# Scaling the query exponentials of a graph layer on VectorE alone

### What is the reference?

```python
q = jax.nn.softmax(q, axis=-2) * SCALE      # over the 32 channels of a head
k = jax.nn.softmax(k, axis=-1)              # over all nodes
context = jnp.einsum('bhdn,bhen->bhde', k, v)
out = jnp.einsum('bhde,bhdn->bhen', context, q)
out = out.transpose(0, 3, 1, 2).reshape(b, n, HIDDEN)
out = rmsnorm(out @ w_out + b_out, g_out)
...
x = x + gnn(xn, ...) + mix(xn)
x = x + ffn(layernorm(x))
```

### What was edited?

VectorE multiplies all 16 heads of a block by their reciprocals in one instruction, where it multiplied 4, at the same place in its list. GpSimd's multiply of 12 heads is gone, and its four gathers stand in a row. One semaphore is left where there were two.

```diff
@@ GpSimd, second sweep @@
             def step_b(s):
-                gather_b(s, (0, 1))
-                t = s - 1
-                if t.within(NB):
-                    n, k = rows_of(t), t.ring(2)
-                    wait(pool, q_sums, 2 * t.n + 2)
-                    qv = q_e[0:n, k].rearrange("p (h d) -> p h d", d=DH)[:, 0:12]
-                    g.tensor_tensor(qv, qv, q_inv[0:n, k, 0:12].unsqueeze(2).to_broadcast([n, 12, DH]), ALU.mult).then_inc(q_scaled, 1)
-                gather_b(s, (2, 3))
+                gather_b(s, (0, 1, 2, 3))
@@ VectorE, second sweep @@
                 if b.within(NB):
                     n, k = rows_of(b), b.ring(2)
                     wait(dve, q_sums, 2 * b.n + 2)
-                    qv = q_e[0:n, k].rearrange("p (h d) -> p h d", d=DH)[:, 12:16]
-                    v.tensor_tensor(qv, qv, q_inv[0:n, k, 12:16].unsqueeze(2).to_broadcast([n, 4, DH]), ALU.mult).then_inc(q_last, 1)
+                    qv = q_e[0:n, k].rearrange("p (h d) -> p h d", d=DH)
+                    v.tensor_tensor(qv, qv, q_inv[0:n, k].unsqueeze(2).to_broadcast([n, 16, DH]), ALU.mult).then_inc(q_scaled, 1)
@@ TensorE, second sweep @@
                     wait(pe, q_scaled, b.n + 1)
-                    wait(pe, q_last, b.n + 1)
                     wait(pe, qt_ready, b.n)
```

More of the change, by code:

```diff
@@ L410, in graph_layer @@
         q_scaled = sem("q_scaled")
-        q_last = sem("q_last")
         idx_ready = sem("idx_ready")
```

### What does the profiler show before the change?

The page is one execution under the profiler, slowest core; times in us unless marked ns, Lnnn a source line. Parts: engine busy times, 40 slices in busy tenths (PEclk is TensorE's granted clock), DMA queues, the critical chain, the costliest instruction groups (busy, mean ns, idle before and its releaser), DMA issues.

```text
span 2831.3 us, 71977 instructions
## 1 busy us (share of the span) xinstructions
PE 2563.6 (91%) x18109; PEld 1938.0 (68%) x18109; DVE 2224.6 (79%) x7581; ACT 1544.4 (55%) x4197; POOL 1818.7 (64%) x1496
## 2 busy tenths in 40 slices
PE   5599999999989999999999813899999999999997
PEld 1477777777768888888888612566666666666665
DVE  8488888888769999999999876666676676766763
ACT  0477777777738888888888810332332332322321
POOL 1366666666678888888888512456656656656562
PEclk7699999999999999999999955999999999999999
DMA  9866666666589999999999602233223223223231
GB/s 287 104 186 192 196 187 191 189 194 186 162 192 258 249 256 252 255 254 255 254 252 257 183 20 35 58 70 80 73 71 80 75 71 79 76 71 78 74 77 41
DMA packets 322340, 433.14 MB, mean 153 GB/s; under 512 B 165517, under 2 KB 243662, under 8 KB 322142
## 3 DMA queue, kind: packets, MB, share of 16 engines
q1 hardware_dynamic: 190270, 290.12, 34.2%
q0 software_dynamic: 106624, 128.86, 23.4%
q10 hardware_dynamic: 25376, 13.31, 2.4%
HBM read 251.42 MB, written 155.23 MB: 144 GB/s over the span
## 4 chain that ended last, share of the span: by engine, by line
PE 60%; DVE 14%; issue 10%; POOL 5%; DMA 5%; ACT 4%; DVEq 1%; POOLq 0%; ACTq 0%; SPq 0%
PE bank L1470 55%; POOL area L661 5%; PE bank L1528 3%; DVE area L1227 2%; ACT area L848 2%; DMA area<-area 2%; PE bank L1512 1%; DVE area L1206 1%; DMA slot_tab<-area 1%; DVE area L1216 1%; DVE area L1317 1%; ACT area L752 1%; DVE area L1194 1%; DVE area L1291 1%; DMA layer_out<-area 1%
## 5 line engine op out<-in xcount | busy, mean ns | idle before, releaser
L661 POOL DMA_INDIRECT area<-agg_tab,idx_b x392 | 617.7, 1576 | 111.6 <-issue 105.2
L873 ACT ACTIVATE area<-bank,b_c 128x512 f32<-128x512 f32 x392 | 269.4, 687 | 723.8 <-PE bank L1470 723.8
L1470 PE MATMUL bank<-area,w_s 128*128 128x512 bf16 x2352 | 520.5, 382 | 40.6 <-DMA area<-area 38.8
L1470 PE MATMUL bank<-w_s,area 128*128 128x256 bf16 x4704 | 521.4, 273 | 0.0
L1470 PEld LDWEIGHTS bank<-w_s,area 128*128 128x128 bf16 x4704 | 460.2, 98 | 63.6
L692 POOL DMA_INDIRECT area<-layer_out,area x196 | 206.7, 1054 | 395.1 <-issue 226.4
L1470 PEld LDWEIGHTS bank<-area,w_s 128*128 128x128 bf16 x2352 | 227.8, 98 | 322.3 <-issue 44.8
L1470 PE MATMUL bank<-area 128*128 128x257 f32 (+5 forms) x1693 | 288.3, 343 | 45.3 <-DVE area L1388 20.8
L1470 PE MATMUL bank<-wc_s,area 128*128 128x256 bf16 (+1 forms) x2352 | 277.2, 275 | 12.6 <-DVE area L1206 12.6
L1470 PEld LDWEIGHTS bank<-area 128*128 128x128 f32 (+4 forms) x1693 | 218.3, 168 | 99.3 <-DVE area L987 34.5
L1418 DVE TENSOR_TENSOR area<-area 128x512 bf16<-128x512 f32 x392 | 271.4, 692 | 13.5
(11 more groups left out here) (299 smaller groups left out, 4997.7 us busy)
## 6 DMA issues: line engine op xcount, KB each, us to landing
area<-in_x SPq DMA_DIRECT2D x194, 512.0 KB, 5.0
xs_tab<-area SPq DMA_DIRECT2D x98, 512.0 KB, 3.3
area<-xs_tab SPq DMA_DIRECT2D x98, 512.0 KB, 7.2
layer_out<-area SPq DMA_DIRECT2D x97, 512.0 KB
agg_tab<-area ACTq DMA_DIRECT2D x1, 12800.0 KB, 62.8
area<-agg_tab,idx_b POOLq DMA_INDIRECT x392, 6.8
area<-layer_out,area POOLq DMA_INDIRECT x196
area<-row_tab,area POOLq DMA_INDIRECT x196
```

The lines of the kernel that those rows point to most:

```text
L661: g.indirect_dma_start(x_r[:, k, j], None, agg_tab, bass.IndirectOffsetOnAxis(ap=idx_b[:, k, j:j + 1], axis=0), bounds_check=TABLE - 1, co ...
L873: sc.activation(h_f[:, m % 4], psum[2 + m % 4][:], ACT.Gelu_apprx_tanh, bias=b1_c[:, m:m + 1]).then_inc(h_act, 1)
L1470: return t_.matmul(o, lhs, rhs, start=first, stop=last)
```

### How fast was the old version?

| | |
|---|---|
| time, median of 3 runs | 2824.76 us (2820.85 to 2833.18) |
| the profiled execution's time / its span | 2833.3 / 2831.3 us |
| busy share of the span: PE, DVE, ACT, POOL | 91%, 79%, 55%, 64% |
| first and last GpSimd multiply of the second sweep (98 of them) | 799.9 and 1602.6 us |
| busy in 1200 to 1300 us, the second sweep: ACT, PEld | 85.4, 85.1 us |

### Did it help?

New time over old: 1.0078, so slower.

| | before | after |
|---|---|---|
| time, median | 2824.33 us (2820.85 to 2833.18, 5 runs) | 2847.06 us (2845.0 to 2849.07, 5 runs) |
| ratio | | 1.0078, 95% interval 1.0067 to 1.0089 |
| span of the profiled execution | 2831.3 us | 2845.0 us |

The change costs 22.7 us. Most of the 9 us lies behind those stretches: from the last row maximum of the sweep to the end of the program this execution took 1,235 us, and those of the five other kernels 1,229 to 1,230.

The account below looks back on a forecast made before the run. Three engines were taken as nearly full in the second sweep, with VectorE's in-order list on the path: 0.40 us more per block less 0.04 slack, 0.36 over 98 blocks, 35 us, giving 2,860 us, between 2,846 and 2,872.

Parts of the forecast that it names:

- The multiply takes 0.69 us for 16 heads, 0.40 us more: VectorE's multiply, 292 ns for four heads, takes 0.69 us for sixteen, like its same-shape subtraction (692 ns): 0.40 us more per block.
- Nearly all of it, 0.36 us per block, lies on the path: Second sweep: the delay passes through VectorE's list and ScalarE's output scaling to the next refinement step; 35 us in all.
- the 0.04 that the prediction took off: Slack per block, in us, for VectorE's waits for TensorE before the row maximum, 1.7 us in 500 us.
- What GpSimd gains is worth nothing, as nobody awaits it: GpSimd falls to about 7.5 us per block and waits more; VectorE shows no wait for gathers, transposes need exponentials a step later.
- The strongest way to the other side: GpSimd paces the second sweep unseen, VectorE's 0.47 us idle per block is slack; time near 2,808 us; over 0.5% faster: 0.03.
- The 8.2 us of VectorE work: In the strongest way to the other side, VectorE's work per block, filling a period of about 8.1 us if some operations shrink.

### Why the prediction held in its direction and overshot in size

The main cause of the loss is VectorE's multiply, which grew from 0.29 to 0.69 us on a list that the second sweep's loop pays for nearly in full. With no multiply on GpSimd in either case, 4 heads on VectorE (the other 12 left unscaled) gave 0.996 of the time before and all 16 heads 1.0078: 33 us of 2822 between them, each ratio with an interval 6 to 8 us wide. By the traces, 28.4 of them lie between the first and the last block of the sweep. The loop's block grew from 8.21 to 8.55 us, and with 8 heads (0.42 us) it was 8.32, in between.

The forecast was 2,860 us, 35 us more, in a range from 2,846 us up; the measured 2,847.06 us lie at its lower edge. Its steps:

- *The multiply takes 0.69 us for 16 heads, 0.40 us more.* Held: 688 ns, up from 292. Taking the duration of another VectorE operation of that shape was enough.
- *Nearly all of it, 0.36 us per block, lies on the path, in each of 98 blocks.* Held roughly in the loop, and not outside it. In the loop it is 0.34 us per block without GpSimd's multiply (8.21 to 8.55), and 0.30 with it (8.26 to 8.56 when a multiply of the same size on constants was put back on GpSimd). By the starts in the timeline, averaged over the loop, the 0.34 are the 0.40 of the multiply, 0.06 more and 0.12 less. The stretch from the start of VectorE's subtraction to its refinement step, which waits for ScalarE, grew from 0.63 to 0.69 us. The stretch from VectorE's small operations to the next row maximum shrank from 0.47 to 0.35 us: with 4 heads the row maximum started 0.04 us behind the modelled end of TensorE's queries in three blocks of four, and with 16 heads 0.1 to 0.4 us behind it (1005 to 1105 us). This slack is three times the 0.04 that the prediction took off from a list of waits showing 1.7 us in 500. Such a list misses short gaps. In the blocks in straight code ahead of the loop and behind it the 0.40 us cost nothing. From block 4 on VectorE mostly waited 0.2 to 0.5 us for the queries there with 4 heads, and not at all with 16, and a block took 7.9 us either way.
- *What GpSimd gains is worth nothing, as nobody awaits it.* This step failed. Taken away alone, VectorE still multiplying 4 heads, GpSimd's multiply brought 11.1 us: 4.3 us in seven blocks ahead of the loop, 2.1 us in six behind it, 4.2 us in the 84 of the loop. By the medians these 11 us are nearly all of the difference between the 35 us forecast and the 22.7 measured. It was right that no wait of VectorE for GpSimd shows, but outside the loop the multiply cost VectorE time without one: VectorE's four-head multiply, 0.28 to 0.29 us in these blocks without a multiply on GpSimd, took 0.73 to 1.42 us in four of the first seven blocks and 0.43 to 0.98 in five of the last seven. In the loop GpSimd's multiply was worth 0.05 us per block.
- *The strongest way to the other side, a GpSimd that paces the sweep unseen, with VectorE's operations shrinking once its multiply is gone.* Its first half could be true by 0.05 us per block and no more: freed of its multiply GpSimd idled 117 us in 500, where 65 us of issue had stood before, and the period fell only from 8.26 to 8.21 us. Its second half was real, but in the ends of the sweep and small, and no run put the loop near 8.1 us. The 8.2 us of VectorE work in it are 8.13 by the prediction's own numbers (8.2 less 0.47, plus 0.40).

How GpSimd cost VectorE time: an instruction of VectorE with its inputs in SBUF was held while a tensor multiply of GpSimd ran. Ahead of the loop the 0.29 us multiply lasted 1.40 us and ended 0.16 us behind GpSimd's; with GpSimd multiplying only constants, VectorE's 0.69 us multiply lasted 1.81 us. Operations with one input in PSUM kept their 0.48 us beside a GpSimd multiply of 1.37 us. The Trainium skill bears on this in "SBUF — State Buffer", section "Who interferes with whom": a VectorE instruction with two SBUF inputs contends with a GpSimd instruction that reads SBUF, and one with at most one SBUF input outside the two-port modes does not; the numbers just given agree. The prediction read the loop's mean of 292 ns, where the two mostly miss each other, and took it for the whole sweep.

Four parts stay open.

- The 0.05 us per loop block that went with GpSimd's multiply at 4 heads: by the starts, 0.03 lie between VectorE's multiply and the weighted sums behind it, where two small factors averaged 236 and 199 ns before and 183 and 166 without, and 0.03 between the subtraction and the refinement step. No run tells whether GpSimd held VectorE there or was itself the slower by as much.
- Part of the start of before was a late landing of gathers, behind which ScalarE stood until 819.1 us (814.4 after), and VectorE 1.99 us behind ScalarE. That block took 10.9 us instead of 7.9, which is 3.0 of the 4.3 us; whether it belongs to GpSimd's multiply was not tried.
- TensorE was busy 98 of 100 us before by its modelled ends. No run made its list shorter, so how far it shares in setting the 8.21 us is not shown.
- By the traces the change costs 17.7 us between the first and the last block, and 22.7 by the medians; the 5 us between are not located.

### What carries over to other kernels?

Price both halves of a move between VectorE and GpSimd: what the receiving engine's list gains in length, and what the giving engine's instruction cost its neighbour by holding it. A held instruction shows as a long busy one and not as a wait, so compare the longest and the shortest of a group, in the blocks before and behind the loop too. What is added to an engine's list is paid where that engine hardly waits (here 85% of it in the loop), and vanishes where it does (here in the straight code, where VectorE waited for TensorE), so price the two separately.

### What did the runs show of the hardware that was not expected?

- A VectorE operation of 128x4 elements that takes 0.16 us lasted 1.89 us beside a GpSimd multiply of 1.37 us. It has one input in SBUF, and no run shows in which mode it ran.
- GpSimd's gathers beside VectorE's SBUF multiply did not lengthen it: 0.69 us, the same as its mean in the loop.
- With 16 heads a block took 7.9 us in straight code (row maxima at 825.54, 833.44 and 841.35 us in the changed kernel) and 8.55 us in the loop. VectorE's gaps put down to issue, ahead of every fourth row maximum and ahead of other steps, account for some 0.2 of the 0.65 us (13.4 us in 500). The runs do not say where the rest goes.
